# First approximation of the inverse root in three LayerNorms: a power on GpSimd in place of logarithm and exponential on ScalarE

## The edit

The logarithm and the exponential (times -0.5) on ScalarE become one power, exponent -0.5, on GpSimd, which reads the variances and an array of exponents that is set once. The Newton step on VectorE stays. In `ORDER` every `lx` now stands directly behind its `var`, and every `rs` directly behind its `lx`; before, other words stood between them in most of the six cases. As GpSimd runs `lx` now, this also fixes its place among GpSimd's words: ahead of `temper` and `b002` in the first norm's second half, and ahead of `vl2` in the second norm.

```diff
 ORDER = """
-ek00 st002 ek02 v00 st001 ek01 st000 ek03 var00 hi3 v01 ev00 lx00 lo3 hi4 v02 rs00 lo4 ev01 n000 v03 ev02 n002
-st010 st011 st013 x000 st012 b000 x002 ev03 hi5 v10 var01 temper b002 n003 n001 b003 x003 ev10 xh002 x001 xh003
-b001 xl002 k10 xh001 xl003 xh000 xl001 lx01 xl000 sc5 rs01 q00 n010 lo5 n011 x010 ek10 q01 xh010 n012 xl010 eq00
+ek00 st002 ek02 v00 st001 ek01 st000 ek03 var00 lx00 rs00 hi3 v01 ev00 lo3 hi4 v02 lo4 ev01 n000 v03 ev02 n002
+st010 st011 st013 x000 st012 b000 x002 ev03 hi5 v10 var01 lx01 rs01 temper b002 n003 n001 b003 x003 ev10 xh002
+x001 xh003 b001 xl002 k10 xh001 xl003 xh000 xl001 xl000 sc5 q00 n010 lo5 n011 x010 ek10 q01 xh010 n012 xl010
...
-st101 sr12 wo02 sm13 vs1 ss13 at10 sn12 res002 se13 st102 vl1 sr13 wo03 tp12 at11 res003 sn13 st103 var10 at12
-vl2 tp13 lx10 rs10 at13 n103 n100 b103 ah11 ah13 al11 ah10 b100 al13 x103 ah12 al10 x100 n101 hz al12 xh100 x101
+var10 lx10 rs10 at12 vl2 tp13 at13 n103 n100 b103 ah11 ah13 al11 ah10 b100 al13 x103 ah12 al10 x100 n101 hz al12
...
-res011 st111 wo12 ws00 wc00 ns00 w01 res012 st112 wo13 ws01 wc01 ns01 w02 res013 st113 var11 lx11 w03 ws02 rs11 wc02
+res011 st111 wo12 ws00 wc00 ns00 w01 res012 st112 wo13 ws01 wc01 ns01 w02 res013 st113 var11 lx11 rs11 w03 ws02
...
-lx21 qk0 sg0 rs21 qk2 n212 rt00 eqk0 n213 x212 xv00 eqk2 n211 xh212 rt01 x213 x211 xh213 xv02 n210 xh211 x210
+var21 lx21 rs21 qk0 sg0 qk2 n212 rt00 eqk0 n213 x212 xv00 eqk2 n211 xh212 rt01 x213 x211 xh213 xv02 n210 xh211
 """
+        root_power = sb("root_power", [P, TH])
-        var_ready, log_ready, std_ready = sem("var_ready"), sem("log_ready"), sem("std_ready")
+        var_ready, std_ready = sem("var_ready"), sem("std_ready")
+            pool.memset(root_power[:, :], -0.5)
+            # on GpSimd
+            def inverse_root(ln, f):
+                pool.wait_ge(var_ready, rank("var")["var", ln, f] + 1)
+                pool.tensor_tensor(rstd[:, f, :], var[:, f, :], root_power[:, :], ALU.pow).then_inc(std_ready, 1)
-            # on ScalarE
-            def inverse_root(ln, f):
-                n = rank("lx")["lx", ln, f]
-                act.wait_ge(var_ready, rank("var")["var", ln, f] + 1)
-                act.activation(rstd[:, f, :], var[:, f, :], ACT.Ln).then_inc(log_ready, 1)
-                act.wait_ge(log_ready, n + 1)
-                act.activation(rstd[:, f, :], rstd[:, f, :], ACT.Exp, scale=-0.5).then_inc(std_ready, 1)
```

More of the change, by code:

```diff
@@ L57 @@
 hi00 lo00 hi10 lo10 hi01 kf0 lo01 hi11 lo11 hi02 lo02 hi12 lo12 hi03 kf1 lo03 hi13 lo13 kf2 hi2 kf3 lo2 st003
-ek00 st002 ek02 v00 st001 ek01 st000 ek03 var00 hi3 v01 ev00 lx00 lo3 hi4 v02 rs00 lo4 ev01 n000 v03 ev02 n002
-st010 st011 st013 x000 st012 b000 x002 ev03 hi5 v10 var01 temper b002 n003 n001 b003 x003 ev10 xh002 x001 xh003
-b001 xl002 k10 xh001 xl003 xh000 xl001 lx01 xl000 sc5 rs01 q00 n010 lo5 n011 x010 ek10 q01 xh010 n012 xl010 eq00
-b012 x011 eq01 q02 b011 xh011 n013 xl011 b010 x012 eq02 b013 q03 xh012 xl012 x013 eq03 k11 xh013 xl013 s00 ek11
@@ L77 @@
-wout12 xh201 n202 xl201 xh200 xl200 x203 res112 x202 xh203 st212 wout13 xh202 xl203 xl202 gl0 res113 st213 var21
-lx21 qk0 sg0 rs21 qk2 n212 rt00 eqk0 n213 x212 xv00 eqk2 n211 xh212 rt01 x213 x211 xh213 xv02 n210 xh211 x210
-xl212 xv01 xh210 xl213 xl210 xl211 rt02 sl0 gl1 gz0 tv00 sg1 tv02 qk1 tv01 xv03 rt10 eqk1 xv10 tv03 xv12 tv10
-rt11 xv04 xv06 tv12 qk3 rt12 sl1 rk cr pn xv13 gz1 eqk3 nt tv04 wh0 tv06 xv07 tv13 wl0 xv05 tv07 xv11 wh1 tv05
-wl1 xv14 tv11 hs tv14 xv15 hm he hr hn xv16 tv15 ht xv17 tv16 hc0 wh2 tv17 hc1 wl2
+ek00 st002 ek02 v00 st001 ek01 st000 ek03 var00 lx00 rs00 hi3 v01 ev00 lo3 hi4 v02 lo4 ev01 n000 v03 ev02 n002
@@ new lines @@
+st010 st011 st013 x000 st012 b000 x002 ev03 hi5 v10 var01 lx01 rs01 temper b002 n003 n001 b003 x003 ev10 xh002
+x001 xh003 b001 xl002 k10 xh001 xl003 xh000 xl001 xl000 sc5 q00 n010 lo5 n011 x010 ek10 q01 xh010 n012 xl010
+eq00 b012 x011 eq01 q02 b011 xh011 n013 xl011 b010 x012 eq02 b013 q03 xh012 xl012 x013 eq03 k11 xh013 xl013 s00
+ek11 q10 sm00 ss00 se00 sr00 s01 eq10 sn00 q11 sm01 tp00 ss01 se01 s02 eq11 sr01 sn01 q12 sm02 tp01 ss02 se02
+s03 eq12 sr02 sn02 q13 sm03 spread tp02 ss03 se03 at00 eq13 sr03 k12 sn03 tp03 at01 ek12 k13 at02 ek13 hi6 v11
@@ new lines @@
+sc6 at03 ev11 lo6 v12 ah01 ah03 al01 ah00 al03 ah02 al00 s10 ev12 al02 vh0 v13 sm10 vl0 ss10 s11 se10 ev13 vh1
+sr10 wo00 sm11 sn10 ss11 hi7 tp10 s12 res000 se11 vh2 st100 sr11 wo01 sm12 sn11 sc7 ss12 tp11 s13 res001 se12
+lo7 vs2 st101 sr12 wo02 sm13 vs1 ss13 at10 sn12 res002 se13 st102 vl1 sr13 wo03 tp12 at11 res003 sn13 st103
+var10 lx10 rs10 at12 vl2 tp13 at13 n103 n100 b103 ah11 ah13 al11 ah10 b100 al13 x103 ah12 al10 x100 n101 hz al12
+xh100 x101 b101 hi8 xl100 wo10 n102 sc8 b102 xh101 xh103 xl101 x102 lo8 xl103 wo11 xh102 res010 xl102 st110 w00
@@ new lines @@
+res011 st111 wo12 ws00 wc00 ns00 w01 res012 st112 wo13 ws01 wc01 ns01 w02 res013 st113 var11 lx11 rs11 w03 ws02
+wc02 ns02 n110 n111 x110 b110 ws03 x111 xh110 b111 ns03 n112 xl110 inv0 n113 x112 b112 xh111 x113 xh112 b113
+xl111 lg0 xh113 xl112 wc03 xl113 w10 lm0 le0 me0 pt0 ws10 w11 pc0 ns10 wc10 pl0 pu0 ps0 ws11 pb00 wc11 ns11 w12
+pse0 pq00 pk00 pr00 pw00 pb01 ws12 w13 pq01 wc12 ns12 pk01 pr01 pw01 pb02 ws13 pb03 pq02 wc13 ns13 pk02 pq03
+pw02 inv1 pk03 pw03 pr03 lg1 pr02 co0 lm1 z01 z00 le1 me1 zh00 z03 zh01 zl00 pt1 z02 pc1 zl01 zh02 pl1 zh03 zl02
@@ new lines @@
+pb10 pu1 pb11 pq10 ps1 zl03 pk10 pb12 pse1 wout00 pw10 pq11 pr10 pk11 pq12 pw11 pr11 pb13 pk12 wout01 pr12 pw12
+pq13 res100 pk13 pr13 pw13 st200 wout02 co1 res101 z11 z10 z13 wout03 st201 zh10 z12 zh11 zl10 zh12 res102 zh13
+zl11 st202 zl12 res103 zl13 st203 wout10 var20 lx20 rs20 wout11 res110 n200 st210 n201 x200 res111 x201 n203
+st211 wout12 xh201 n202 xl201 xh200 xl200 x203 res112 x202 xh203 st212 wout13 xh202 xl203 xl202 gl0 res113 st213
+var21 lx21 rs21 qk0 sg0 qk2 n212 rt00 eqk0 n213 x212 xv00 eqk2 n211 xh212 rt01 x213 x211 xh213 xv02 n210 xh211
@@ L82 @@
+x210 xl212 xv01 xh210 xl213 xl210 xl211 rt02 sl0 gl1 gz0 tv00 sg1 tv02 qk1 tv01 xv03 rt10 eqk1 xv10 tv03 xv12
+tv10 rt11 xv04 xv06 tv12 qk3 rt12 sl1 rk cr pn xv13 gz1 eqk3 nt tv04 wh0 tv06 xv07 tv13 wl0 xv05 tv07 xv11 wh1
+tv05 wl1 xv14 tv11 hs tv14 xv15 hm he hr hn xv16 tv15 ht xv17 tv16 hc0 wh2 tv17 hc1 wl2
 """
@@ L741, in _ @@
             do = {"temper": temper, "lo": low, "b": bias, "sn": normalise_probs, "spread": heads_rows, "pw": weigh,
-                  "z": mixed, "vl": value_weights_low, "hz": clear_turned, "hn": lambda: normalise(0), "sl": keep_picks, "pn": place_pairs}
+                  "z": mixed, "vl": value_weights_low, "hz": clear_turned, "hn": lambda: normalise(0), "sl": keep_picks, "lx": inverse_root, "pn": place_pairs}
             for kind, *a in FRONT:
@@ L1007, in _ @@
             do = {"hi": high, "sc": scaled, "ek": lambda f, c: project_bias(kT, "k", f, c, 1),
-                  "eq": lambda f, c: project_bias(qT, "q", f, c, 0), "lx": inverse_root, "n": norm, "xh": high_turned,
+                  "eq": lambda f, c: project_bias(qT, "q", f, c, 0), "n": norm, "xh": high_turned,
                   "se": exp_scores, "ah": high_attended, "ws": squares, "wc": spectrum, "le": exp_logits, "pc": take_pi,
```

## What the kernel has to compute

```python
def _layernorm(x, axis=-1, eps=1e-05):
    m = jnp.mean(x, axis=axis, keepdims=True)
    v = jnp.var(x, axis=axis, keepdims=True)
    return (x - m) / jnp.sqrt(v + eps)

x = x + _L0_xattn_ref(_layernorm(x), ctx_1024, ctx_1024, ...)   # 16 heads, causal, softmax
x = x + _L0_attn_ref(_layernorm(x), ...)                        # softmax over 16 heads
x = x + _L0_ffn_ref(_layernorm(x), ...)                         # 8 heads, 8 experts, sigmoid gates, top 2
```

## Baseline

| | before |
|---|---|
| median of 3 runs | 858.17 us (856.62 to 860.32) |
| the profiled execution's own time | 857.92 us |
| its span | 856.2 us |
| TensorE matmul busy | 800.5 us (93%) |
| VectorE busy | 607.3 us (71%) |
| ScalarE busy | 298.4 us (35%) |
| GpSimd busy | 353.4 us (41%) |
| mean granted TensorE clock | 0.972 of full speed |

### Its profile

The page is one execution under the profiler, slowest core; times in us unless marked ns, Lnnn a source line. Parts: engine busy times, 40 slices in busy tenths (PEclk is TensorE's granted clock), DMA queues, the critical chain, the costliest instruction groups (busy, mean ns, idle before and its releaser), DMA issues.

```text
span 856.2 us, 17119 instructions
## 1 busy us (share of the span) xinstructions
PE 800.5 (93%) x6549; PEld 397.5 (46%) x6550; DVE 607.3 (71%) x1194; ACT 298.4 (35%) x408; POOL 353.4 (41%) x367
## 2 busy tenths in 40 slices
PE   6889969868988997999999999999999999999898
PEld 2445444433644443544544554454454455445443
DVE  4523664587797677548786886887788687688896
ACT  5833743533602112421351242134135223231710
POOL 2532461232006350463283357428427534751053
PEclk9999979968999999999999999999999999999999
DMA  9330115000000333397288649819846962984676
GB/s 335 133 150 4 41 38 175 1 2 0 2 2 0 110 100 133 119 351 278 77 289 306 221 145 357 297 39 343 296 158 233 344 240 98 362 283 153 240 241 194
DMA packets 56216, 147.45 MB, mean 172 GB/s; under 512 B 7680, under 2 KB 10816, under 8 KB 54112
## 3 DMA queue, kind: packets, MB, share of 16 engines
q1 hardware_dynamic: 43040, 108.91, 35.5%
q0 software_dynamic: 12544, 36.71, 13.0%
q10 hardware_dynamic: 576, 1.05, 0.4%
HBM read 93.40 MB, written 53.25 MB: 171 GB/s over the span
## 4 chain that ended last, share of the span: by engine, by line
PE 81%; DVE 11%; DMA 3%; issue 3%; ACT 1%; SPq 0%; ACTq 0%; DVEq 0%
PE bank L1566 57%; PE bank L1878 9%; PE bank L1892 5%; DVE r_w L1395 2%; DMA outs_dram<-r_mid 2%; PE bank L1859 2%; PE bank L1843 2%; PE bank L1608 1%; DMA r_v<-qk_t 1%; PE bank L1654 1%; PE bank L1638 1%; PE bank L1672 1%; PE bank L1828 1%; PE bank L1717 1%; ACT r_mid L959 1%
## 5 line engine op out<-in xcount | busy, mean ns | idle before, releaser
L1566 PE MATMUL bank<-r_split,xt_split 128*128 128x512 f16 x1536 | 344.0, 380 | 0.0
L1566 PEld LDWEIGHTS bank<-r_split,xt_split 128*128 128x128 f16 x1536 | 149.8, 98 | 168.5 <-issue 1.4
L717 POOL DMA_INDIRECT rows_dram<-r_w,r_pt x112 | 141.0, 1259 | 145.5 <-ACT r_w L945 111.9
L1395 DVE SCALAR_TENSOR_TENSOR r_w<-bank,gate_h,r_w 128x128 f32<-128x128 f32 x448 | 156.8, 350 | 48.9 <-PE bank L1566 35.2
L730 POOL DMA_INDIRECT r_qk<-outs_dram,r_pt x112 | 113.2, 1010 | 93.7 <-DVE r_pt L1439 46.9
L1878 PE MATMUL bank<-r_w,r_mid 128*128 x483 | 107.2, 379 | 4.0 <-ACT r_w L959 2.3
L1566 PE MATMUL bank<-xt_split,r_v 128*128 128x512 f16 x384 | 84.6, 379 | 2.1 <-DVE r_w L1395 1.2
L1878 PEld LDWEIGHTS bank<-r_w,r_mid 128*128 128x128 f16 x483 | 47.2, 98 | 60.2 <-issue 9.0
L1566 PE MATMUL bank<-r_w,xt_split 128*128 128x512 f16 (+1 forms) x288 | 56.0, 354 | 4.5 <-issue 3.5
L1566 PEld LDWEIGHTS bank<-xt_split,r_v 128*128 128x128 f16 x384 | 37.0, 98 | 48.3 <-ACT r_mid L959 3.1
L926 ACT ACTIVATE r_w<-r_stage 128x2048 f16<-128x2048 f32 x14 | 26.0, 1902 | 82.5 <-DMA r_stage<-o_w 82.5
(11 more groups left out here) (213 smaller groups left out, 969.6 us busy)
## 6 DMA issues: line engine op xcount, KB each, us to landing
outs_dram<-r_w SPq DMA_DIRECT2D x42, 512.0 KB, 4.2
outs_dram<-r_mid SPq DMA_DIRECT2D x35, 512.0 KB, 4.2
r_stage<-v_w SPq DMA_DIRECT2D x8, 2048.0 KB
r_stage<-o_w SPq DMA_DIRECT2D x8, 2048.0 KB
r_v<-qk_t SPq DMA_DIRECT2D x8, 512.0 KB, 9.3
r_v<-gate_dram SPq DMA_DIRECT2D x8, 512.0 KB, 6.8
xres<-x SPq DMA_DIRECT2D x2, 1024.0 KB, 12.3
out<-xres SPq DMA_DIRECT2D x8, 256.0 KB, 3.4
```

The costliest lines, as they stand in the source:

```text
L717: pool.indirect_dma_start(rows_dram, bass.IndirectOffsetOnAxis(ap=pos_now[:, n:n + 1], axis=0), ctx_rows[:, t, :], None).then_inc(rows_sca ...
L1395: ins = dve.scalar_tensor_tensor(out=v, in0=part, scalar=scale, in1=v, op0=ALU.mult, op1=ALU.add)
L1566: last = pe.matmul(bank[:, 0:width], stat(a, k), mov(b, k), start=(k == 0 and (a, b) == (0, 0)), stop=(k == KD - 1 and a == 1))
```

## A guess before measuring

The prediction took TensorE to bound the kernel, with matmul 93% of the span. Its terms of 1.6, 1, 1.5 and perhaps 1 us summed to 5.1 us, giving 853.1 us, range 849.0 to 858.0.

## On the chip

Run time stayed within half a per cent, down by 0.41%.

The changed kernel took 854.0 us (median of 20 runs, 851.23 to 857.77) against 857.85 us of the kernel before in the same measurements (20 runs, 855.47 to 860.32): ratio 0.9959, 95% interval 0.9946 to 0.9972, so 3.5 us less by the ratio. The profiled execution took 855.29 us, with a span of 853.5 us.

A forecast was written before the change was run, and what follows sets the result against it.

The forecast's parts named there:

- faster by over 0.5%: Whole kernel: the case of a time more than 0.5% below the kernel before, chance 0.56.
- in the second half of the first norm TensorE's stop of 1.64 us closes, worth 1.6 us: First norm, second half: TensorE stood 1.64 us behind ScalarE; that gap should close, gaining 1.6 us.
- in the second norm the variance's wait of 2.3 us for GpSimd's subtraction goes, worth 1 us: Second norm: GpSimd's 4.06 us operation would start after the variance, removing 2.3 us of delay; counted as 1 us.
- at the gates 1.5 us, as the sigmoid no longer stands behind the exponential's table load: Gates: the sigmoid's table load, which precedes VectorE's chain, would come earlier; up to 2.5 us, counted as 1.5.
- the other halves give 1 us: Norm halves not counted separately: together perhaps 1 us of gain.
- a power costs 0.4 to 1.2 us: Six powers on GpSimd, 4 numbers a partition: estimated at 0.4 to 1.2 us each.
- The strongest rival, a power of 4 us: GpSimd power of 4 us or more: VectorE waits, some 2 us on four paths, 866 us; slower by over 0.5%: 0.09.
- one table load has to come back ahead of the softmax: ScalarE: of twelve removed table loads of 1.28 us, one must return ahead of the first softmax exponential.
- it can gain only where TensorE stands still there: First 232 us, where the three LayerNorms sit: gains only at TensorE's standstills, and they should carry to the end.

## Review

### Why the prediction was right in its range and wrong in its reason

**The measured outcome.** The kernel became 0.4% faster (854.0 us; 857.85 before), and the main cause is a load of weights, not the path from variance to normalised tile. In the kernel before, two activation table loads of 1.28 us stood on ScalarE ahead of the scaling of a weight matrix; the 2 MB load of the experts' values, which waits for that weight's low part on GpSimd, started at 45.55 us and ran until 55 us, and only then did the next packet of instructions land. TensorE stood for 2.16 us at 55.4 us, and its next 12 products ran at 1.2 GHz and took 4.43 us instead of 2.75. Without the table loads the load started at 41.34 us and was over by 52 us. With the two loads of that queue put back to 45.8 and 46.3 us in the changed kernel, all else kept, it took 857.63 us (ratio to the kernel before 1.0001, 0.9985 to 1.0016). With that load cut to an eighth in the kernel before, logarithm and exponential kept, it took 854.73 us (0.9961, 0.9945 to 0.9978). The stop also grows with the time at which the packet landed: 0.51 us at 53.1 us (changed kernel), 1.17 at 53.8 (new order with logarithm and exponential), 2.16 at 55.1 (kernel before), 2.43 at 55.8 (the two loads put back). That the instruction packet stood behind the load's packets in a DMA engine is inferred: the runs show that the packet came at 55 us instead of 53, and that the stop goes and comes with the load.

The Trainium skill, "Advanced Engine Details and Errata", section "ISA Cache", states cache lines of 16 KB, 256 instructions. The trace agrees: the stop stands behind a block of 128 matmuls and their 128 weight loads, and one packet of the instruction queue is 0.02 MB.

**The sum, 5.1 us for 853.1 us.** The gain came out at 3.5 us, and the time lay well inside the range of 849 to 858. That is luck in the main: in the traces the places that the sum names gave about 1 us together (0, -1.8, +1.7 and +1.1), and 3.2 us arose at a place that it doesn't name. The chance given to "faster by over 0.5%", 0.56, went to the wrong side of that bound: 0.4% lies within it.

**Step: in the second half of the first norm TensorE's stop of 1.64 us closes, worth 1.6 us.** Wrong. That stop went, but one of 2.97 us came at 36.3 us, ahead of it, and the next tile was turned at 41.85 us instead of 41.67. With the Newton step moved directly behind the variance, three of its operations took 1.2 us each instead of 0.16 beside GpSimd's bias additions, and VectorE turned to the tiles that TensorE needed 2 us later (36.69 us against 34.63). With the power in the old order the tiles came first and the products behind them waited only 0.21 us, but then a Newton operation took 3.93 us beside a GpSimd operation of 4.06 us, and TensorE stopped for 2.72 us. The prediction looked at what ScalarE releases, not at what VectorE would stand behind.

**Step: in the second norm the variance's wait of 2.3 us for GpSimd's subtraction goes, worth 1 us.** Wrong in sign. The variance became short, but GpSimd starts that subtraction right after the power, and the first Newton operation ran into it and took 4.01 us; the last attention block waited for VectorE's transpose behind it. The lead of the changed kernel fell there from 3.7 to 1.9 us. With the subtraction moved behind a later bias addition this operation took 0.16 us, and the stretch was 2.1 us shorter than in the changed kernel (the kernel 852.99 us, ratio 0.9940, 0.9918 to 0.9963), but only 0.3 us shorter than in the kernel before. So even without the collision the forecast 1 us wasn't there.

The Trainium skill, "SBUF — State Buffer", section "SBUF: two separate sides", calls the port pair that VectorE and GpSimd share an exclusive lock, held for the whole instruction, and names VectorE operations with two SBUF inputs among those that need it. The trace agrees: 4.01 us beside a GpSimd operation of 4.06 us, 0.16 us without it.

**Step: at the gates 1.5 us, as the sigmoid no longer stands behind the exponential's table load.** Right. The sigmoid ran at 220.55 instead of 225.72 us, and the lead grew from 2.6 us to 4.3 us, that is by 1.7 us. VectorE's chain now starts behind the Newton step (its last operation at 221.95 us), as the sigmoid is over before it. Each of the five traces with the power has these 1.7 us, the one with unused logarithms and exponentials too, and neither of the two others with logarithm and exponential has them: what counts here is that ScalarE no longer waits for the variance ahead of the sigmoid, not the length of its table loads.

**Step: the other halves give 1 us.** Right in size for one of them, the second norm's second half: the lead grew by 1.1 us between 124 and 159 us. The other two gave nothing that the traces show: in the first norm's first half the products at 31.2 us came 1.2 us earlier, and that was gone by 42 us (it can have brought the weight's scaling, and so the load, forward by at most 1.3 us), and in the third norm's first half the lead fell. What else the lead did is the clock in blocks that are alike in both kernels. At 159 us 12 products took 4.44 us before and 2.75 after (+1.7); between 190 and 211 us 2.0 us were lost, 1.1 of them where 24 products took 8.14 us instead of 7.03; near 260 us 1.5 us were lost, where two and then 14 small products took 1.03 and 2.77 us instead of 0.60 and 1.69. Five of the six other traces show the last one too, with and without the change, so it is not put down to it.

**Step: a power costs 0.4 to 1.2 us.** Right: 1.02 us. The strongest rival, a power of 4 us, didn't come.

**Step: one table load has to come back ahead of the softmax.** Wrong: twelve went and none came back; between the first table load, in the first 5 us, and the sigmoid's at 215.94 us the changed kernel has none, and the softmax exponentials of both attentions lie between them. No term of the sum used this load.

**What the order did.** The power in the old order took 854.41 us (0.9958, 0.9945 to 0.9971); the new order with logarithm and exponential took 857.26 us (1.0000, 0.9987 to 1.0013). By these times the kind of operation gave the gain and the moved words nothing. In the old order less of it arose at the load: in its trace, of an unusually short execution (849.63 us), TensorE came to the place 2.4 us late, had no stop there and was 1.25 us ahead behind it; the rest isn't traced to its places. With unused logarithms and exponentials added to the changed kernel, only their time on ScalarE coming back, it took 856.4 us (0.9988, 0.9973 to 1.0004): about two thirds of the gain went, so ScalarE's time counts, though in that trace it was lost at 40 us, in a longer wait and a block at half the clock, and not at 55.

The step that failed most is the one that wasn't taken: "it can gain only where TensorE stands still there" was true, but only the surroundings of the norms were searched for such places. A stop of 2.16 us stood at 55.4 us, put down to a VectorE operation that TensorE doesn't wait for, and a block at half the clock behind it.

### What to carry to other kernels

When an engine gets time back, follow what it releases up to the transfers: the queue that waits for its results will start its loads earlier, and a large load can stop an engine, here most likely by holding up its instructions. Where a stop of TensorE is put down to an operation that it has no wait for, look at the instruction queue's packets and at the transfers beside them. Small VectorE operations moved next to a long GpSimd operation can each grow to that operation's length, so a moved word needs the neighbours on both engines checked.

### What the runs showed of the hardware

- A power of two SBUF operands on GpSimd took 1.02 us at 128x4 float32, where a multiplication at 128x16 took 0.22 us.
- TensorE stopped for 2.16 and 2.43 us between two blocks where a 2 MB load ran until about 55 us, for 1.17 us where it ended between 53 and 54 us, and for 0.21 to 0.51 us at the same boundary where it was over, small, or TensorE came later; behind the two long stops the 12 products took 4.43 us, at half the clock.
- Each of the eight traces has a further stop of 0.8 to 1.6 us near 100 us, inside a block of small matmuls, with hardly any data moving (4 to 7 GB/s); in three (the kernel before, the changed one, the one with the subtraction moved) the 12 products behind it also ran at half the clock, 4.24 to 4.45 us instead of 2.76. That follows neither the power nor the order, so 1.6 us there are not put down to a change.
- One table load of 1.28 us stands ahead of the logarithm and another ahead of the exponential at each of the six places. The Trainium skill, "ScalarE: Activation LUTs", section "What ACT_TABLE_LOAD costs", gives 1283 ns for a load, as measured here. It adds about 1380 ns of drain for a switch; these rows show none: the load at 36.05 us was over at 37.33, and the logarithm started at 37.34.
